# Routed groups of seven batches and one in place of six and two, with smaller rings, in a linear-attention and mixture-of-experts layer

**Trace summary.** The page is one execution under the profiler, slowest core; times in us unless marked ns, Lnnn a source line. Parts: engine busy times, 40 slices in busy tenths (PEclk is TensorE's granted clock), DMA queues, the critical chain, the costliest instruction groups (busy, mean ns, idle before and its releaser), DMA issues.

```text
span 280.2 us, 6501 instructions
## 1 busy us (share of the span) xinstructions
PE 223.0 (80%) x1383; PEld 167.4 (60%) x1383; DVE 203.0 (72%) x688; ACT 167.5 (60%) x652; POOL 206.4 (74%) x194
## 2 busy tenths in 40 slices
PE   0599999999989889898785139999999999999000
PEld 0244565666545455454453039999999899998000
DVE  6899889999979798797997666555455546554913
ACT  3244458989677686776766546677677565675000
POOL 3067658879889898988977777777777777777730
PEclk9999999999999999999995557999999999999655
DMA  6970000000101001010011375543333344277655
GB/s 171 309 181 10 1 2 0 1 14 30 38 21 40 29 29 32 29 39 30 30 48 62 121 155 142 142 109 102 102 102 93 97 117 113 69 270 265 179 164 182
DMA packets 31174, 25.72 MB, mean 92 GB/s; under 512 B 4856, under 2 KB 28033, under 8 KB 31138
## 3 DMA queue, kind: packets, MB, share of 16 engines
q1 hardware_dynamic: 22550, 14.75, 19.4%
q0 software_dynamic: 4352, 8.47, 9.3%
q10 hardware_dynamic: 4236, 2.10, 2.7%
HBM read 13.54 MB, written 12.27 MB: 92 GB/s over the span
## 4 chain that ended last, share of the span: by engine, by line
PE 56%; POOL 18%; issue 9%; DVE 6%; ACT 5%; DMA 3%; ACTq 1%; POOLq 1%; DVEq 1%; SPq 0%
PE ps L1023 14%; PE ps L940 13%; PE ps L1033 12%; POOL outer L433 8%; POOL dispatched L461 7%; PE ps L902 5%; PE ps L1014 3%; POOL returned L470 3%; PE ps L948 2%; PE ps L1035 1%; PE ps L904 1%; DMA bias_bc<-b_o 1%; DMA back<-returned 1%; PE ps L951 1%; PE ps L962 1%
## 5 line engine op out<-in xcount | busy, mean ns | idle before, releaser
L470 POOL DMA_INDIRECT returned<-y_sb,xt x72 | 71.7, 996 | 22.0 <-issue 15.9
L433 POOL TENSOR_TENSOR outer<-qkv 128x1024 f32<-128x1024 f32 x32 | 62.6, 1956 | 22.2 <-ACT qkv L545 21.7
L461 POOL DMA_INDIRECT dispatched<-rows,slot x64 | 62.8, 981 | 16.9 <-issue 14.5
L940 PE MATMUL ps<-outer,causal 128*128 128x512 f32 x128 | 63.6, 620 | 9.1 <-POOL outer L433 9.1
L876 DVE TENSOR_SCALAR y_sb<-ps,xt 128x128 f32<-128x128 f32 (+1 forms) x80 | 28.1, 351 | 41.6 <-PE ps L1035 39.8
L1023 PE MATMUL ps<-xT,back 128*128 128x128 f32 (+1 forms) x320 | 53.0, 294 | 1.1 <-ACT hT L603 0.6
L1033 PE MATMUL ps<-w_sb,hT 128*128 x320 | 48.9, 279 | 0.0
L603 ACT ACTIVATE hT<-ps,b_col 128x128 f32<-128x128 f32 (+1 forms) x160 | 47.0, 356 | 1.2 <-PE ps L1023 0.7
L670 DVE TENSOR_TENSOR prod<-ps,qkv 128x1024 f32<-128x1024 f32 x32 | 39.1, 1222 | 9.4 <-PE ps L940 9.2
L1023 PEld LDWEIGHTS ps<-xT,back 128*128 128x128 f32 x320 | 43.1, 198 | 3.2 <-ACT xT L595 1.7
L1033 PEld LDWEIGHTS ps<-w_sb,hT 128*128 128x128 f32 x320 | 42.7, 194 | 0.4 <-issue 0.2
(11 more groups left out here) (154 smaller groups left out, 356.8 us busy)
## 6 DMA issues: line engine op xcount, KB each, us to landing
xt<-dispatched SPq DMA_DIRECT2D x64, 65.0 KB, 1.9
back<-returned SPq DMA_DIRECT2D x8, 512.0 KB, 4.4
x_sb<-x SPq DMA_DIRECT2D x8, 256.0 KB, 4.3
out<-x_sb ACTq DMA_DIRECT2D x8, 256.0 KB, 2.4
dispatched<-padding SPq DMA_DIRECT2D x18, 65.0 KB
returned<-y_sb,xt POOLq DMA_INDIRECT x72, 2.4
w_sb<-w SPq DMA_DIRECT2D x1, 1024.0 KB, 6.8
w_sb<-w SPq DMA_DIRECT2D x2, 512.0 KB, 8.0
```

The source lines that it names most:

```text
L433: pool.tensor_tensor(outer[:, g % OUTER_RING, :].rearrange("p (h b a) -> p h b a", h=HEADS, b=DH), k, v, ALU.mult).then_inc(outer_done, 1)
L461: pool.indirect_dma_start(out=dispatched[:, :], out_offset=bass.IndirectOffsetOnAxis(ap=slot[:, g * K + k:g * K + k + 1], axis=0), in_=row ...
L470: pool.indirect_dma_start(out=returned[:, :], out_offset=bass.IndirectOffsetOnAxis(ap=xt[:, n % G, D:D + 1].bitcast(I32), axis=0), in_=y_s ...
L940: mm = pe.matmul(ps_run[g % 2][:, u, :], causal[:, :], outer[:, g % OUTER_RING, 512 * u:512 * (u + 1)], start=True, stop=True)
```

**Timings so far.**

| What | Value |
|---|---|
| Time, median of 3 runs | 281.99 us (281.63 to 282.11) |
| The profiled execution: its time / its span | 282.14 us / 280.2 us |
| Busy share of the span: PE, DVE, ACT, POOL | 80%, 72%, 60%, 74% |
| Mean granted TensorE clock | 0.923 |
| Dispatch scatters (L461): count, mean of one, median to landing | 64, 981 ns, 2.3 us |
| Return scatters (L470): count, mean of one, median to landing | 72, 996 ns, 2.4 us |
| Loads of a full block: median to landing | 1.9 us |
| DVE's wait ahead of its first weight copy, put down to issue (L869) | 1.58 us |
| Final table on DVE: first and last instruction start | 166.88 us, 171.00 us |

**Computes.**

```python
x = x + attn(layernorm(x))          # causal linear attention, 16 heads of 8
xm = layernorm(x).reshape(-1, 128)  # 4096 tokens
probs = softmax(xm @ Wg)            # 8 experts
topk_p, topk_i = top_k(probs, 2)    # each token goes to two experts
for e in range(8):                  # rows of expert e
    h = relu(xs @ W1[e] + b1[e])    # 128 -> 256
    ye = h @ W2[e] + b2[e]          # 256 -> 128
    y = y + m * ye
y = y * p_sorted[:, None]
x = x + zeros.at[tok_idx].add(y)
```

**Patch.** The first group takes seven batches and the second one. The ring of loaded rows and results has 16 places in place of 20, the ring of weight copies 4 in place of 8, as less of `back` is left free. The tables are read in chunks of 16 entries; with 56 full blocks in the first group, the fourth chunk holds only entries of the first group, and the condition for which table it waits is written by that. The counts of blocks, scatters and loads stay the same.

```diff
-    GROUPS = ((0, 6), (6, 8))
+    GROUPS = ((0, 7), (7, 8))
...
-    G = 20
+    G = 16
     W = 4
-    W1_RING = 8
+    W1_RING = 4
...
-    assert FULL[0] % READ == 0 and 2 * E == READ and FULL[1] == READ and BLOCKS - FIRST_BLOCKS <= G
+    assert 2 * E == READ and (FULL[0] + E) % READ == 0 and BLOCKS - FIRST_BLOCKS <= G
...
             def load_block(n):
                 own = chunk(n)
                 if own is not None:
-                    sp.wait_ge(table_done[1 if n >= SPLIT.start else 0], 5)
+                    sp.wait_ge(table_done[1 if own.stop > FULL[0] + E else 0], 5)
```

More of the change, by code:

```diff
@@ L588, in bias_registers @@
                 if own is not None:
-                    act.wait_ge(table_done[1 if n >= SPLIT.start else 0], 5)
+                    act.wait_ge(table_done[1 if own.stop > FULL[0] + E else 0], 5)
                     bias_at.update(zip(own, read(mybir.EngineType.Activation, b1_at[0:1, own.start:own.stop], (E - 1) * HC)))
@@ L861, in registers @@
                 if own is not None:
-                    dve.wait_ge(table_done[1 if n >= SPLIT.start else 0], 5)
+                    dve.wait_ge(table_done[1 if own.stop > FULL[0] + E else 0], 5)
                     w1_from.update(zip(own, read(mybir.EngineType.DVE, w1_at[0:1, own.start:own.stop], (E - 1) * H)))
@@ L1007, in registers @@
                 if own is not None:
-                    pe.wait_ge(table_done[1 if n >= SPLIT.start else 0], 5)
+                    pe.wait_ge(table_done[1 if own.stop > FULL[0] + E else 0], 5)
                     w2_from.update(zip(own, read(mybir.EngineType.PE, w2_at[0:1, own.start:own.stop], (E - 1) * D)))
```

**Outcome.** The kernel now needs 0.74% more time.

| What | Before | Changed |
|---|---|---|
| Median of 11 runs | 281.99 us | 283.74 us (282.74 to 285.00) |
| Ratio to the kernel before, 95% interval | | 1.0074 (1.0052 to 1.0095) |
| The profiled execution: its time / its span | 282.14 / 280.2 us | 284.41 / 282.4 us |
| Last dispatch scatter, start | 174.66 us | 174.29 us |
| First return, start | 175.93 us | 177.86 us |

The account below looks back on a forecast made before the run. The prediction took GpSimd's scatter queue as the bound, with only the first return's start and the tail setting the end. Its terms, 2.2 - 1.35 + 0.3 = 1.1 us, gave 283.1 us, range 281.2 to 285.2 us.

Parts of the forecast that it names:

- The first return moves by 2.2 us: Start of the returns: GpSimd's first return scatter goes from 175.93 us to about 178.1 us, 2.2 us later.
- late loads: Start: first group's blocks load only once the 56th dispatch has landed; first transpose near 170.8 instead of 165.70 us, 5 us later.
- held final table: Start: fifth weight copy waits for the first block's hidden matmuls; VectorE's table starts near 173.2 us, first result held until 177.9.
- its own terms, 2.3, 1.6 and 1.9 us: Before the first transpose: 56th dispatch lands after about 2.3 us, register reads take 1.6 us, a load 1.9 us.
- GpSimd never catches up and is not starved: During the 72 returns, 1.30 us apart: TensorE is always ahead, so only the first return's start and the tail set the end.
- ten microseconds of lead for TensorE: Routed blocks: rings of 16 still leave TensorE some ten microseconds of lead, so nothing else should starve GpSimd.
- One batch in the tail saves a pair of additions, 1.35 us: Tail after the last return: one batch instead of two saves a pair of additions, 1.35 us.
- The overlap with the first group's traffic costs 0.3 us: Tail: seven loads back and their stores start 12 returns before the end, not 20, overlapping last scatter and load; about 0.3 us lost.

**Why the prediction was right in direction and 0.6 us short.**

**What made the kernel slower, in one sentence:** its first group of seven batches lets the first block be loaded only after 56 dispatch scatters in place of 48, and the final table then stands behind a weight copy that waits for this block, so that GpSimd, whose scatters set the pace from there to the end, began its 72 returns 2 us late (177.86 against 175.93 us) and ended them 2 us late (270.39 against 268.33 us). With groups of six and two kept and only that later start and the ring of four copies put in, the kernel took 284.33 us, ratio 1.0088 (1.0055 to 1.0121).

- *The first return moves by 2.2 us.* Right in size: 1.9 us by the clock, 2.3 us measured from the last dispatch. The two causes, late loads and a held final table, were right too. With the table moved one copy earlier the kernel took 282.90 us, and its first return started 2.40 us behind the last dispatch in place of 3.57 us. That is 1.1 us more than the 1.27 us of before, which the late loads make. The held table makes 1.2 us by this pair of executions and 0.6 us against three executions with the held table and a ring of 20 places in place of 16, where 2.99 to 3.00 us passed. The smaller ring of weight copies alone costs nothing: with four copies and no late loads the kernel took 281.46 us, ratio 0.9986 (0.9968 to 1.0005). That the forecast size came so close is in part luck. The forecast had the first transpose 6.4 us after the start of the 56th dispatch (170.8 less 164.44 us), though its own terms, 2.3, 1.6 and 1.9 us, add up to 5.8 us; measured are 5.80 us (170.00 less 164.20 us). Against that, it had the first return start 0.2 us behind the first result (178.1 and 177.9 us), and it starts 0.87 us behind the result's end (177.86 and 176.99 us). The two errors nearly cancel.
- *GpSimd never catches up and is not starved.* Right in the profiled execution, where from first to last return 92.5 us pass, against 92.4. Not right always. The prediction counted ten microseconds of lead for TensorE; a ring of 16 lets a load be issued only when the return 16 blocks back has landed, and at the blocks of two halves between the groups TensorE did wait for loads. In one execution of the changed kernel with the loads back of the first seven batches cut to an eighth, its clock then fell to half and GpSimd lost 3.5 us. The Trainium skill, "TensorE: Matmul & The Clock Gate", Part 1, calls the throttled clock the default that activity releases. By that rule the trace of this execution agrees, as the fall from 1.00 to 0.50 came behind a stretch in which TensorE was busy for 2.41 of 4 us. Busy for 2.47 of 4 us in the kernel with the table one copy earlier, though, it kept its clock of 1.00, so what tips it isn't shown. In the changed kernel's own profile the waits were shorter (3.08 of 4 us busy) and the clock stayed at 1.00. With 20 places the waits for loads are gone and the highest time was 284.15 us in place of 285.0 us (285.91 us with the execution outside the 11). How often such a fall is behind the changed kernel's spread isn't shown.
- *One batch in the tail saves a pair of additions, 1.35 us.* Right as a term: only one pair of 1.4 us is left. With 20 places and the other traffic cut, the tail was 10.6 us, 1.3 us less than the 11.9 us of before.
- *The overlap with the first group's traffic costs 0.3 us.* This is the step that failed, by its size. From the last return to the load back the changed kernel takes 3.92 us in place of 2.84 us, and the load back 4.05 in place of 3.55 us: 1.6 us, which eats the 1.35 us of the additions and leaves the tail at 12.0 us against 11.9 us. In two other executions with the same traffic, one with the table earlier and one with 20 places, the two together were 1.2 and 1.45 us longer than before. That it is the traffic is shown by cutting it: with 20 places kept, the first seven batches' loads back cut to an eighth and their stores to a quarter took the kernel from 283.32 to 282.23 us (ratios 1.0052 and 1.0006, intervals apart), the landing from 3.48 to 2.33 us and the load back from 3.76 to 3.57 us. What the loads and the stores each do is not shown. The last scatter landed the later the more was moved meanwhile: 2.27 us with 153 GB/s, 2.70 us with 249 GB/s (small loads alone), 3.48 us with 326 and 354 GB/s; but in one execution with full loads, too, only 254 GB/s were moved, and it landed in 2.72 us. The last load back took 4.29 us with full stores and 3.57 us with small ones, but 3.76 us in one execution with both kinds full. The Trainium skill says in "DMA: Bandwidth & Descriptors", Issuing engines are not separate DMA queues, that what the scalar, sync and gpsimd engines issue runs on the same 16 DMA engines and interleaves. The trace agrees: scatters of GpSimd, loads of SyncE and stores of ScalarE together moved 349 GB/s from 270 to 274 us, and the scatter in between landed in 3.48 us; before, 142 GB/s were moved in that stretch, and the last scatter had landed in 2.27 us.

The sum: 2.1 us at the last return, less 1.35 and plus 1.6 in the tail, gives 2.3 us, which is the 2.27 us between the two profiled executions (284.41 and 282.14 us). The ratio, 1.0074, is 2.1 us. The medians differ by 1.75 us; the profiled execution lies in the upper half of the changed kernel's range.

**What to carry to other kernels.**

When work is split into a first group that overlaps with a producer and a second that ends the kernel, moving the split has a price at both ends: a larger first group starts later, and its bulk traffic moves toward the end. Ask for the queue that is never idle between the two (here GpSimd's scatters), and count the change by when its first item can start. The tail that got less work here got shorter only with the other traffic cut; so add up the bytes that now fall into it, not just the instructions that leave it.

**What the runs showed of the hardware.**

- The last scatter of 128 rows landed 2.27 to 3.48 us after its start: 2.27 us with 153 GB/s moved meanwhile, 2.33 us with 112, 2.69 to 2.72 us with 231 to 254, 3.48 us with 326 and 354 GB/s. One load back of 512 KB took 3.57 to 4.45 us.
- Three waits of TensorE of 0.71 to 0.77 us each, within 5 us, were followed by a granted clock of 0.50 for about 6.5 us in one execution, and the returns of GpSimd, which had set the pace, came 3.5 us late. Three waits of 0.47, 0.62 and 0.91 us in another execution were followed by no fall.
